# Feature-pair products of a recommendation tower: two rows per matmul in some groups, other copies, layers placed later

## The diff under test

In groups 0 to 4, 7, 8, 11 and 12 (`is_wide`) one matmul multiplies two rows at once: 64 columns against 64 columns, of whose 64x64 result the two 32x32 blocks on the diagonal are used; two such matmuls stand side by side. The product buffer alternates by group there; in the other groups it stays divided by halves of a group. ScalarE and VectorE each copy a wide group's products in two copies of 32 partitions, and all product copies now write runs of the step index instead of strided elements. The second layer comes after the last unit of its group (after the first in group 15), the third layer and the copies around it later too, and in group 15 ScalarE finishes h1 first. The 16 warm-up matmuls ahead of the id spreads become 8, and 7 more follow the spreads.

```diff
-    WARM_UP = 16
+    WARM_UP = 8
+    KEEP_WARM = 7
...
-        gram = psum("gram", [P, QPG, TPQ, P])
+        gram = psum("gram", [P, 2, TPG, HP])
...
-        def products(g, q):
-
-            return gram[:, q, :, 0:F]
-
-        def quad_sums(g, q):
+        def is_wide(g):
+            return g < GPC + 1 or g % GPC in (3, 0) and g < GROUPS - 1
+        def wide_products(g, n):
+            lanes = slice(n * QUAD, (n + 1) * QUAD)
+            return gram[lanes, g % 2, :, n % 2 * F:(n % 2 + 1) * F].rearrange("p t j -> p j t")
+        def wide_sums(g, n):
+            t0 = g % GPC * TPG
+            return sums[n * QUAD:(n + 1) * QUAD, g // GPC % 2, :, t0:t0 + TPG]
+        def narrow_bank(q):
+            return gram[:, q, :, :].rearrange("p (t x) b -> p t (x b)", x=2)[:, :, 0:F]
+        def narrow_products(q):
+            return narrow_bank(q).rearrange("p t j -> p j t")
+        def narrow_sums(g, q):
             t0 = (g % GPC * QPG + q) * TPQ
-            return sums[:, g // GPC % 2, :, t0:t0 + TPQ].rearrange("p j t -> p t j")
+            return sums[:, g // GPC % 2, :, t0:t0 + TPQ]
...
+            def wait_sums(g, q):
+                if g == 0:
+                    return
+                if is_wide(g - 1):
+                    copied = g if not is_wide(g) and q == (g - 1) % 2 else g - 1
+                    if copied:
+                        pe.wait_ge(sums_act, copied)
+                        pe.wait_ge(sums_dve, copied)
+                else:
+                    pe.wait_ge((sums_act, sums_dve)[g % 2 if is_wide(g) else q], g)
             def multiply(g, t0, t1):
                 for tile in range(t0, t1):
                     q, t = tile // TPQ, tile % TPQ
                     if tile == 0:
                         pe.wait_ge(parts_act, act_parts(g))
                         pe.wait_ge(parts_dve, dve_parts(g))
-                    if g and t == 0:
-                        pe.wait_ge((sums_act, sums_dve)[q], g)
+                    if t == 0 and (q == 0 or not is_wide(g)):
+                        wait_sums(g, q)
                     for kd in range(KD):
-                        for n in range(FPG):
-                            row = tile * FPG + n
-                            its = e[:, g // 2 % 2, g % 2, kd, row * F:(row + 1) * F]
-                            last = nc.tensor.matmul(gram[QUAD * n:QUAD * (n + 1), q, t, 0:F], its, its,
-                                                    start=(kd == 0), stop=(kd == KD - 1))
+                        if is_wide(g):
+                            for c in range(2):
+                                row = tile * FPG + 2 * c
+                                its = e[:, g // 2 % 2, g % 2, kd, row * F:(row + 2) * F]
+                                last = nc.tensor.matmul(gram[HP * c:HP * (c + 1), g % 2, tile, :], its, its,
+                                                        start=(kd == 0), stop=(kd == KD - 1))
+                        else:
+                            for n in range(FPG):
+                                row = tile * FPG + n
+                                its = e[:, g // 2 % 2, g % 2, kd, row * F:(row + 1) * F]
+                                last = nc.tensor.matmul(narrow_bank(q)[QUAD * n:QUAD * (n + 1), t, :], its, its,
+                                                        start=(kd == 0), stop=(kd == KD - 1))
                     if t == TPQ - 1:
-                        last.then_inc(quads_multiplied, 1)
+                        last.then_inc(multiplied, 1)
...
+            for _ in range(KEEP_WARM):
+                nc.tensor.matmul(gram[:, 0, 0:4, :].rearrange("p t b -> p (t b)"), warm[:, 0:P], warm[:, :],
+                                 start=True, stop=True)
...
-                    if done >= 0 and phase == 3 and n == 1:
+                    if done >= 0 and phase == 3 and n == (0 if g == GROUPS - 1 else len(units) - 1):
                         second_layer(done)
-                    if done >= 0 and (phase == 3 and n == 2 if g == GROUPS - 1 else phase == 0 and n == 1 and done):
-                        third_layer(done if g == GROUPS - 1 else done - 1)
+                    if done >= 1 and phase == 0 and n == 2:
+                        third_layer(done - 1)
             multiply(GROUPS - 1, 0, TPG)
+            third_layer(CHUNKS - 2)
...
             def copy_products(g):
-                act.wait_ge(quads_multiplied, g * QPG + 1)
+                act.wait_ge(multiplied, g * QPG + (QPG if is_wide(g) else 1))
                 if g // GPC >= 2:
                     act.wait_ge(flip_done, g // GPC - 1)
-                copy(quad_sums(g, 0), products(g, 0)).then_inc(sums_act, 1)
+                if is_wide(g):
+                    copy(wide_sums(g, 0), wide_products(g, 0))
+                    copy(wide_sums(g, 1), wide_products(g, 1)).then_inc(sums_act, 1)
+                else:
+                    copy(narrow_sums(g, 0), narrow_products(0)).then_inc(sums_act, 1)
...
+                if g == GROUPS - 1:
+                    finish_h1(done)
                 if g > LATE:
                     copy_products(g - 1)
                 for n, i in enumerate(units_of(g)):
@@ -616,18 +664,18 @@
                         copy_looked_rows(g)
                     if done >= 0 and phase == 2 and n == 0:
                         copy_packed(done)
-                    if 0 < g <= LATE and n == 1:
+                    if 0 < g <= LATE and n == (len(units_of(g)) - 1 if is_wide(g - 1) else 1):
                         copy_products(g - 1)
-                    if done >= 0 and phase == 3 and n == 0:
+                    if done >= 0 and phase == 3 and n == 0 and g < GROUPS - 1:
                         finish_h1(done)
                     if done >= 0 and phase == 3 and n == 1 and g == GROUPS - 1:
                         finish_h2(done)
                     if done >= 1 and phase == 0 and n == 0:
                         finish_h2(done - 1)
-                    if done >= 1 and phase == 0 and n == 2:
+                    if done >= 1 and phase == 0 and n == len(units_of(g)) - 1:
                         finish_y(done - 1)
+            copy_products(GROUPS - 1)
             finish_y(CHUNKS - 2)
-            copy_products(GROUPS - 1)
...
-                nc.vector.tensor_copy(quad_sums(g, 1), products(g, 1)).then_inc(sums_dve, 1)
+                if is_wide(g):
+                    nc.vector.tensor_copy(wide_sums(g, 2), wide_products(g, 2))
+                    nc.vector.tensor_copy(wide_sums(g, 3), wide_products(g, 3)).then_inc(sums_dve, 1)
+                else:
+                    nc.vector.tensor_copy(narrow_sums(g, 1), narrow_products(1)).then_inc(sums_dve, 1)
```

More of the change, by code:

```diff
@@ L161, in dlrm_tower @@
         parts_dve = sem("parts_dve")
-        quads_multiplied = sem("quads_multiplied")
+        multiplied = sem("multiplied")
         sums_act = sem("sums_act")
@@ L265, in last_p2 @@
         def last_p2(n):
-            return gram[:, n, 0, :]
+            return gram[:, n, 0:2, :].rearrange("p t b -> p (t b)")
         last_p3 = p1[0:1, 0, :]
@@ L551, in copy_looked_rows @@
                 if g >= 4:
-                    act.wait_ge(quads_multiplied, (g - 3) * QPG)
+                    act.wait_ge(multiplied, (g - 3) * QPG)
                 its = looked_up[:, g, :, :, :].rearrange("p k b f -> p (k b) f")
@@ L675, in copy_products @@
             def copy_products(g):
-                dve.wait_ge(quads_multiplied, g * QPG + 2)
+                dve.wait_ge(multiplied, (g + 1) * QPG)
                 if g // GPC >= 2:
                     dve.wait_ge(flip_done, g // GPC - 1)
-                nc.vector.tensor_copy(quad_sums(g, 1), products(g, 1)).then_inc(sums_dve, 1)
+                if is_wide(g):
[3 more added lines that the diff above has]
+                    nc.vector.tensor_copy(narrow_sums(g, 1), narrow_products(1)).then_inc(sums_dve, 1)
             def flip(c, j0, j1):
```

## The computation

```python
# 512 rows, 32 id fields; tables of 1000, 1250 or 12500 rows x 256, float32
e = stack([tbl_f[ids[:, f]] for f in range(32)], axis=1)      # [512, 32, 256]
dots = einsum('bnd,bmd->bnm', e, e)                            # per row, all field pairs
z = dots[:, iu, ju]                                            # i < j: 496 pairs
h = concatenate([z, dense_ctx], axis=1)                        # [512, 512]
h = maximum(h @ W_top1 + b_top1, 0)                            # 512 -> 512
h = maximum(h @ W_top2 + b_top2, 0)                            # 512 -> 256
y = h @ W_top3                                                 # 256 -> 1
```

## The kernel as it stood

| what | value |
|---|---|
| median of 3 runs | 275.11 us (274.55 to 277.45) |
| the profiled execution | 273.63 us, span 271.6 us |
| mean granted TensorE clock | 0.717 of full |
| TensorE busy | 172.0 us (63%), 2912 matmul records |
| GpSimd busy | 100.3 us (37%) |
| VectorE, ScalarE busy | 79.9 us, 78.3 us (29% each) |
| chain that ended last | PE 52%, issue 25%, unknown queue 13%, ACT 6%, DVE 2% |

### Its profile

The page is one execution under the profiler, slowest core; times in us unless marked ns, Lnnn a source line. Parts: engine busy times, 40 slices in busy tenths (PEclk is TensorE's granted clock), DMA queues, the critical chain, the costliest instruction groups (busy, mean ns, idle before and its releaser), DMA issues.

```text
span 271.6 us, 6575 instructions
## 1 busy us (share of the span) xinstructions
PE 172.0 (63%) x2912; PEld 133.2 (49%) x2912; DVE 79.9 (29%) x193; ACT 78.3 (29%) x202; POOL 100.3 (37%) x108
## 2 busy tenths in 40 slices
PE   6995333033069998555727655586574998659776
PEld 5772111011048786343615444384462888539665
DVE  2962201001058884101201122011010722621142
ACT  5353101000066863211302211123121534531421
POOL 3787777777300000647365374606344000000000
PEclk9799555555558999655665555559586599995999
DMA  5999997663200000223131222302212000000000
GB/s 150 249 252 262 260 254 194 188 194 107 66 0 0 1 0 0 69 72 97 40 110 55 72 80 60 100 18 65 73 40 78 5 5 4 6 2 2 2 5 0
DMA packets 9453, 21.99 MB, mean 81 GB/s; under 512 B 3274, under 2 KB 3918, under 8 KB 9347
## 3 DMA queue, kind: packets, MB, share of 16 engines
q0 software_dynamic: 4992, 13.64, 18.3%
q1 hardware_dynamic: 3977, 7.83, 10.9%
q10 hardware_dynamic: 456, 0.11, 0.2%
HBM read 21.56 MB, written 0.00 MB: 79 GB/s over the span
## 4 chain that ended last, share of the span: by engine, by line
PE 52%; issue 25%; another core or an unknown queue 13%; ACT 6%; DVE 2%; DMA 1%; DVEq 0%; ACTq 0%
PE gram L405 15%; PE turned L388 9%; PE turned L368 8%; PE gram L368 8%; PE p L425 6%; PE p L434 3%; ACT front L518 3%; PE turned L499 1%; ACT small_hi L518 1%; ACT h L579 1%; DMA base_sb<-row_base 1%; PE p L441 1%; PE gram L506 1%; DVE front L687 1%
## 5 line engine op out<-in xcount | busy, mean ns | idle before, releaser
L346 POOL DMA_INDIRECT rows<-tables,idx x96 | 92.5, 964 | 104.4 <-PE turned L388 74.2
L405 PE MATMUL gram<-front 128*32 128x32 f32 x2048 | 47.8, 219 | 39.3 <-issue 37.6
L405 PEld LDWEIGHTS gram<-front 128*32 128x32 f32 x2048 | 34.5, 128 | 51.5 <-issue 46.0
L673 DVE COPY front<-turned 128x256 f32<-128x256 f32 (+1 forms) x56 | 22.1, 403 | 106.9 <-remote 56.2
L518 ACT ACTIVATE front<-turned 128x256 f32<-128x256 f32 (+1 forms) x56 | 21.5, 389 | 91.8 <-remote 45.9
L368 PE MATMUL turned<-one_hot,small_hi 125*128 125x512 f32 x48 | 20.3, 512 | 39.0 <-issue 19.6
L658 DVE TENSOR_SCALAR one_hot<-ids_all,small_rows_sb 125x512 fp32r<-125x512 f32 x48 | 23.4, 488 | 53.7 <-remote 27.3
L388 PE MATMUL turned<-ident,rows 64*128 64x64 f32 x416 | 32.1, 275 | 7.8 <-issue 5.9
L518 ACT ACTIVATE small_hi<-front 125x256 fp32r<-125x256 f32 x48 | 19.1, 423 | 51.7 <-issue 23.3
L368 PEld LDWEIGHTS turned<-one_hot,small_hi 125*128 125x128 f32 x48 | 10.6, 241 | 45.6 <-issue 22.0
L388 PEld LDWEIGHTS turned<-ident,rows 64*128 64x128 f32 x416 | 22.5, 169 | 15.0 <-issue 9.5
(11 more groups left out here) (67 smaller groups left out, 106.0 us busy)
## 6 DMA issues: line engine op xcount, KB each, us to landing
front<-small_tables SPq DMA_DIRECT2D x6, 448.0 KB
front<-tables SPq DMA_DIRECT2D x4, 448.0 KB
rows<-tables,idx POOLq DMA_INDIRECT x96
front<-small_tables SPq DMA_DIRECT2D x4, 224.0 KB
w_sb<-w SPq DMA_DIRECT2D x1, 512.0 KB
w_sb<-w_pairs SPq DMA_DIRECT2D x9, 48.0 KB
front<-small_tables SPq DMA_DIRECT2D x4, 104.0 KB
front<-tables SPq DMA_DIRECT2D x2, 104.0 KB
```

The costliest lines, as they stand in the source:

```text
L346: pool.indirect_dma_start(rows[:, p % ROW_PAIRS, n, :], None, tables, bass.IndirectOffsetOnAxis(its, 0)).then_inc(row_in[p % ROW_PAIRS][n] ...
L405: last = nc.tensor.matmul(gram[QUAD * n:QUAD * (n + 1), q, t, 0:F], its, its, start=(kd == 0), stop=(kd == KD - 1))
L673: nc.vector.tensor_copy(gathered_half(p, i, 1), turned_half(p, i, 1)).then_inc(parts_dve, 1)
```

## Forecast, written ahead of the run

Between about 107 and 203 us TensorE was taken as paced by neither arithmetic nor a semaphore but starved for instructions while gathers hold the DMA engines. Sum: 275.1 - 15 + 4 - 2 = 262 us, range 252 to 274.

## Timing with the edit

Change in run time: -3.3%.

The changed kernel takes 265.13 us (median of 10 runs, 263.11 to 270.84) against 274.89 us (median of 10, 271.76 to 278.29): 9.8 us faster. The ratio of the fast executions alone is 0.967, 95% interval 0.962 to 0.972; the medians are of all ten. The profiled execution took 266.87 us, its span is 264.8 us.

What follows compares the result with a forecast made beforehand.

Steps and rivals of the forecast that it cites:

- The crawl is starvation for instructions while gathers hold the DMA engines: TensorE, about 107 to 203 us: four or five product records every 1.44 us while GpSimd issues gathers, read as instruction starvation.
- 3 us off for each of five wide groups, 15 us: Groups 0 to 4, beside the gathers: 90 records instead of 154 remove most of GpSimd's wait, 15 us in all.
- Groups 7, 8, 11 and 12 pay 1 us each: Wide groups 7, 8, 11, 12: products take 2.3 us against 1.32 us at full clock, costing 4 us in all.
- Some 2 us: Near the end: finishing h1 first removes the second layer's 1.77 us wait for ScalarE, some 2 us gained.
- The crawl lasts as long as the batch whatever is issued: Strongest opposing case, gather stretch: crawl unshortened, wide products add time, 287 us; slower was given 0.14.
- The warm-ups: Warm-up matmuls around the id spreads: claimed to change nothing that ends, as lookups there soon wait for table loads.

## Review

### Why the prediction was right, and where its terms were off

The forecast was 262 us (252 to 274) where 265.13 us came out, 9.8 us less than before. The part of the mechanism that carried the sum held: fewer records beside a batch, an earlier next batch. The reading of the crawl as code held up by busy DMA engines did not. Two of the sum's terms were too large, in opposite directions, and one gain was in another place than said; that the total came so close is in part luck.

**What made the kernel faster.** Beside each batch of gathers TensorE crawls at four to five matmul records per 1.44 us, whether they have 2, 32 or 64 columns, and the next batch starts only when TensorE has turned its group. Two rows per matmul halve the records of a group's products (128 to 64), so less is left when a batch ends. With the wide groups taken out of the changed kernel, and all else kept, it took 268.74 us against 262.1 us: they are worth 6.6 us, the larger part of the gain. The first five intervals between batch starts show it: 57.8 us without them, 51.5 us with them. The granted clock in this stretch was 0.53 without them and 0.67 with them; no run holds it fixed, but between the end of a crawl and the next batch, where the time was saved (1.7 to 2.9 us in the kernel before, 0.8 to 1.6 us after), both kernels ran at half clock. The other part is the second layer, moved behind the turn that releases the last batch: the interval ahead of that batch fell from 15.5 to 11.9 us. With the layers alone put back it was 15.5 us again, but the kernel took 264.52 us (257.36 to 268.54) against 262.1 us, a spread too wide to show that some 2 us are left at the end. By the medians 6.6 and 2.4 us make up 9.0 of the 9.5 us measured on the chip of these runs; the second of them is not clear of the spread.

**Step by step.**

- "The crawl is starvation for instructions while gathers hold the DMA engines": shown in two parts, not in the third. It needs the gathers: without the later ones, and with as many packets of code, it is gone, and the kernel takes 209.0 us instead of 274.0 (the crawl can't be all of these 65 us: GpSimd's waits between batches, which a faster TensorE could shorten, were 35.0 us). It goes by the number of instructions: its pace is the same for 2, 32 and 64 columns. But that the DMA engines hold up TensorE's code is not what the traces show: from 137.1 to 143.2 us the kernel before crawls while no code is on its way and the gathers keep the DMA engines busy for 37% of the time. What arrives so slowly stays open. Adding 320 tiny matmuls, beside the gathers or behind them, did not settle it, since the granted clock was lower with them. Blocks of code are behind another thing, the single stalls of 1.1 to 1.3 us without gathers. The Trainium skill, page "Runtime: NRT & Kernel Launch", section "Instruction fetch mechanics", says that code comes in 16 KiB blocks of 256 instructions over a DMA queue of the sequencer, and calls the cost of crossing from one to the next "mostly hidden". The block size agrees with this case (0.38 MB in 23 packets is 16.5 KB each; 128 records with their weight loads are 256 instructions, and a stall stood every 126 to 127); "mostly hidden" does not for these stalls, each of 1.1 to 1.3 us in 3.8 us. The sum did not need this reading, only the pace and the record counts.
- "3 us off for each of five wide groups, 15 us": the step that failed in size. They gave 6.3 us, 1.25 us each. I took nearly all of GpSimd's wait (3.3 to 4.4 us) as removable. But 2.3 to 2.9 us of it stay in the changed kernel: after the last gather's start the crawl goes on for 2.3 us (130.33 to 132.66 us), of which 1.4 us fall into the wait, and then products and the last rows' turns take 1.0 us more. And the wide products take 1.12 us for sixteen at half clock, 0.07 us each where a narrow one takes 0.02, so the fast start of a batch probably gets through fewer of them.
- "Groups 7, 8, 11 and 12 pay 1 us each": the price itself was nearly right, 2.08 against 1.32 us, 0.76 us a group. But the stage behind the last batch became no longer (69.1 to 69.9 us with wide groups, 69.8 without): TensorE idles there 2.2 to 3.0 us by "issue" with wide groups and 5.8 us without, among it a stall of 2.3 us amid the turns of a late group, with no gather near. What the wide groups cost is about what this saves. This term should have been about zero.
- "Some 2 us" for finishing h1 first: the wait of 1.77 us ahead of the last second layer is gone, but the stage behind the last batch with the layers at their old places is 1 us shorter, not longer. With the change, turns in that stage wait 3.7 us for ScalarE, 2.87 us of it in one place; with the layers at their old places they wait 0.8 us. The gain of the layers' places is the 3.6 us in the gather stage, which the forecast, reading groups 5 and 6 as unchanged, did not see although the wait of 7.10 us ahead of the last batch stood in the trace.
- "The crawl lasts as long as the batch whatever is issued", the way to 287 us: its condition came true. At the third batch the crawl ended 2.3 us after the last gather's start in the kernel before (127.78 to 130.13 us) and after (130.33 to 132.66 us). The time fell all the same, because the fewer records left less to do behind the crawl, 1.0 us for 2.9.
- The warm-ups, said to change nothing that ends, were not tried alone. The first batch starts between 104.5 and 114.5 us in the traces of kernels that do nearly the same up to there, so a microsecond there could not be seen.

So 15 - 4 + 2 = 13 us was forecast, and about 7 us (products, early and late together) and some 2 us (layers, within the spread) measured: the gain early was put 9 us too high and the cost late 4 us too high, and the errors partly cancelled.

### What to carry to other kernels

Where TensorE idles in small steps amid one group of matmuls, with "issue" named and no semaphore, count instructions rather than columns: fewer, larger matmuls can win even when they take longer by themselves, but only where such idle time is on the path. Where a transfer's start waits for one engine's instruction, whatever stands ahead of that instruction in program order delays the transfer: put work that nothing waits for behind it. And in such a loop take as removable only what lies above the floor that one cycle shows, here 2.3 us of each wait. A name for a bottleneck ("starved for code") is worth checking against the queue that would have to be busy: here it was empty.

### What the runs showed of the hardware

- Beside indirect gathers issued 1.25 us apart TensorE got through only four or five matmul records (with their weight loads) per 1.44 us, with no packet on its code queue (137.1 to 143.2 us). Without gathers it ran 480 records in 13 us (107 to 120 us), with single stalls near 1.2 us, the one at 119.6 to 120.9 us right behind a packet of code.
- Products of 32 columns four side by side take 10 ns a record at the full clock (1.32 us for 128); of 64 columns two side by side, 32 ns (2.08 us for 64), 70 ns at half clock (1.12 us for 16).
- 320 matmuls of 2 columns, spread over five late groups that stall little, made the stage behind the last batch 26.5 us longer: their own issue is some 11 us of it (eight in 0.28 us), and the granted clock of those stretches was 0.60 to 0.80 where it had been 0.84 to 0.99.
- The first batch of gathers starts up to 10 us apart from trace to trace (104.5 to 114.5 us), more than the change is worth: traces of single executions of this kernel can't be compared without lining them up at that point.
